# Rows of h scattered to expert slots in the shared part, then loaded as quarters and transposed by VectorE

**Profile.** The page is one execution under the profiler, slowest core; times in us unless marked ns, Lnnn a source line. Parts: engine busy times, 40 slices in busy tenths (PEclk is TensorE's granted clock), DMA queues, the critical chain, the costliest instruction groups (busy, mean ns, idle before and its releaser), DMA issues.

```text
span 900.1 us, 19256 instructions
## 1 busy us (share of the span) xinstructions
PE 876.8 (97%) x4600; PEld 772.1 (86%) x4601; DVE 473.7 (53%) x967; ACT 397.1 (44%) x699; POOL 294.7 (33%) x374
## 2 busy tenths in 40 slices
PE   5999999999999999999999999999999999999994
PEld 3888888888888888889999999999999999999993
DVE  6787797647788755533442444434443543344221
ACT  4457465434233334423543545435444544445331
POOL 1000000000004777413444444444444444544442
PEclk9899999999999999999999999999999999999997
DMA  7734464422432373336765776667567766674442
GB/s 270 249 106 137 133 210 153 152 90 92 147 102 78 105 249 103 104 94 157 168 144 113 168 177 161 136 131 173 127 127 172 169 148 139 141 182 72 77 86 36
DMA packets 55268, 125.51 MB, mean 139 GB/s; under 512 B 8832, under 2 KB 15008, under 8 KB 55232
## 3 DMA queue, kind: packets, MB, share of 16 engines
q1 hardware_dynamic: 36352, 85.51, 28.4%
q0 software_dynamic: 18592, 39.04, 24.7%
q10 hardware_dynamic: 288, 0.52, 0.2%
HBM read 97.12 MB, written 27.94 MB: 139 GB/s over the span
## 4 chain that ended last, share of the span: by engine, by line
PE 95%; DVE 2%; DMA 1%; issue 0%; ACT 0%; POOL 0%; SPq 0%; ACTq 0%; POOLq 0%
PE ps_gu L1192 19%; PE ps_gu L1194 19%; PE ps_gu L1193 19%; PE ps_sy L1192 10%; PE ps_sy L1193 10%; PE ps_sy L1194 10%; PE ps_gu L1338 3%; PE ps_sy L1320 2%; PE ps_tr L1320 2%; DMA acc_first<-in_x 1%; DMA out_rows<-y_ring,scatter_row 1%; PE ps_tr L1211 0%; PE ps_tr L1210 0%; DVE stats L650 0%; DVE acc_first L671 0%
## 5 line engine op out<-in xcount | busy, mean ns | idle before, releaser
L1192 PE MATMUL ps_gu<-weights,ht_hi 128*128 x576 | 198.3, 344 | 0.7 <-DVE act_buf L1135 0.7
L1194 PE MATMUL ps_gu<-weights,ht_lo 128*128 x576 | 186.5, 324 | 0.0
L1193 PE MATMUL ps_gu<-weights,ht_hi 128*128 x576 | 186.4, 324 | 0.0
L1449 POOL DMA_INDIRECT out_rows<-y_ring,scatter_row x72 | 114.3, 1588 | 210.4 <-ACT y_ring L589 146.4
L1129 DVE TENSOR_TENSOR at_lo<-ps_gu,at_hi 128x384 fp32r<-128x384 f32 x72 | 40.2, 558 | 265.6 <-ACT at_hi L577 265.5
L1415 POOL DMA_INDIRECT slot_rows<-payload,slot_i x64 | 70.4, 1100 | 275.5 <-DVE slot_i L928 250.1
L1192 PE MATMUL ps_gu<-sht,wsh 128*128 128x512 f32 (+1 forms) x360 | 139.5, 388 | 1.8 <-DVE sht L750 1.8
L1193 PE MATMUL ps_gu<-sht,wsh 128*128 128x512 f32 (+1 forms) x360 | 139.0, 386 | 0.0
L1194 PE MATMUL ps_gu<-sht,wsh 128*128 128x512 f32 (+1 forms) x360 | 138.9, 386 | 0.0
L589 ACT ACTIVATE y_ring<-ps_sy,scatter_row 128x512 f32<-128x512 f32 x72 | 49.5, 687 | 167.8 <-PE ps_sy L1194 114.6
L1192 PEld LDWEIGHTS ps_gu<-weights,ht_hi 128*128 128x128 f32 x576 | 108.9, 189 | 0.9 <-issue 0.9
(11 more groups left out here) (189 smaller groups left out, 1378.8 us busy)
## 6 DMA issues: line engine op xcount, KB each, us to landing
sh_stage<-in_sh SPq DMA_DIRECT2D x44, 768.0 KB, 4.5
stage<-in_gu SPq DMA_DIRECT2D x64, 352.0 KB, 4.4
stage<-in_dn SPq DMA_DIRECT2D x32, 256.0 KB
h_rows<-hn_ring SPq DMA_DIRECT2D x16, 256.0 KB, 5.4
hn_ring<-h_rows SPq DMA_DIRECT2D x48, 64.0 KB, 2.8
out_rows<-acc_first SPq DMA_DIRECT2D x12, 256.0 KB, 2.2
stage<-in_dn SPq DMA_DIRECT2D x16, 192.0 KB, 4.1
acc_first<-in_x SPq DMA_DIRECT2D x2, 1024.0 KB, 10.0
```

The costliest lines, as they stand in the source:

```text
L1192: pe.matmul(dst, lhs_hi, rhs_hi, start=start, stop=False)
L1193: pe.matmul(dst, lhs_hi, rhs_lo, start=False, stop=False)
L1194: return pe.matmul(dst, lhs_lo, rhs_hi, start=False, stop=stop)
L1449: pool.indirect_dma_start(out, bass.IndirectOffsetOnAxis(ap=scatter_row[:, b, 0:1], axis=0), y_ring[:, b, :], None, bounds_check=TOKENS + ...
```

**Old kernel.**

- time, median of 3 runs: 901.12 us (900.92 to 902.87)
- profiled execution: its time, its span: 902.89 us, 900.1 us
- TensorE matmul busy: 876.8 us (97%)
- TensorE weight load busy: 772.1 us (86%)
- VectorE busy: 473.7 us (53%)
- ScalarE busy: 397.1 us (44%)
- GpSimd busy: 294.7 us (33%)
- DMA, mean rate: 139 GB/s, 125.51 MB
- chain that ended last: TensorE 95%, VectorE 2%, DMA 1%

**Reference program.**

```python
x = x + xattn(ctx_512, layernorm(x))               # elementwise, from a rank-one sigmoid
h = layernorm(x)                                   # 2048 tokens, H = 512
probs = softmax(h @ gate_w.T)                      # 16 experts
w, idx = top_k(probs, 4); w = w / w.sum()          # 4 experts for each token
shared = (silu(h @ Ws_gate) * (h @ Ws_up)) @ Ws_down * sigmoid(h @ vec)      # inner width 1408
sparse = sum over e of combine[:, e] * ((silu(h @ Wg[e]) * (h @ Wu[e])) @ Wd[e])   # inner width 352
return x + shared + sparse
```

**Change tried.** Once the rows of h are in DRAM, the change loads all 16 row tiles back into SBUF, appends to each row its token number and its 16 combine weights (rows of 544 floats), and scatters each tile four times, once for each of a token's experts, to `sorted_rows` in DRAM (64 indirect DMAs). That tensor was filled with empty rows before (21 DMAs of 4 tiles of rows, one after each of the first slots). In the expert part SyncE loads each tile of slots as quarters, four plain DMAs with runs of 512 bytes, and VectorE transposes it (STREAM_TRANSPOSE); the gather and `transpose_h` are gone. SyncE issues a new expert's gate/up chunks and its down chunks in two successive steps. Accumulating scatters alternate between two semaphores, and one waits only for those of the tiles before its own expert's first tile and for the one two tiles back. Top-4, the counting and the slot numbers take fewer VectorE operations (doubling sums instead of one add for each tile and expert), from slot 20 to slot 29 instead of 20 to 33. The gate/up weights come in another row order.

```diff
+def load_rows(t):
+    landed = rows_a_in if t < ROWS_A else rows_b_in
+    sp.dma_start(row_of_tile(t)[:, 0:H], h_dram[t * P:(t + 1) * P, :]).then_inc(landed, 16)
+
+def load_slot_quarters(n, b):
+    at_least(sp, eturned, n - 1)
...
+    rows = sorted_dram.rearrange("(n s r) c -> n s r c", s=KC, r=P // KC)[bass.ds(n, 1), :, :, :]
+    for i in range(KC):
+        sp.dma_start(quarters[i * P // KC:(i + 1) * P // KC, b, :].rearrange("r (s f) -> r s f", s=KC),
+                     rows[:, :, :, i * P:(i + 1) * P].rearrange("o s r f -> r (o s) f")
+                     ).then_inc(equarters_in[b], 16)
...
-            with sp.Fori(0, SLOT_TILES) as n:
+            def expert_step(n, b):
+                load_slot_quarters(n + 2, b)
+                if not isinstance(n, int) or n > 0:
+                    with sp.If(walked(sp, LOAD_AT, n - 1) > 0):
+                        load_unit(walked(sp, NEXT_AT, n - 1), walked(sp, UNIT_AT, n - 1) + 2, DN_CHUNKS)
                 with sp.If(walked(sp, LOAD_AT, n) > 0):
-                    load_unit(walked(sp, NEXT_AT, n), walked(sp, UNIT_AT, n) + 2)
+                    load_unit(walked(sp, NEXT_AT, n), walked(sp, UNIT_AT, n) + 2, GU_CHUNKS)
...
+def turn_quarters(n, b):                                     # VectorE
+    dve.wait_ge(equarters_in[b], (n // 2 + 1) * (KC * 16))
+    at_least(dve, ehtlo_done, n - 1)
+    v.transpose(ht_rows[:, b, :].rearrange("p (m s r) -> p s m r", m=KC, s=KC),
+                quarters[:, b, :].rearrange("p (s f m) -> p s m f", s=KC, m=KC)).then_inc(eturned, 1)
...
                 ht_low(n + 1, (b + 1) % 2)
+                turn_quarters(n + 2, b)
                 middle(n)
...
-def transpose_h(n, b):                                       # TensorE
-    pe.wait_ge(gathered[b % 2], (n // 2 + 1) * 16)
-    at_least(pe, ehtlo_done, n - 1)
-    for k in range(KC):
-        ins = pe.transpose(ps_ht[b % 2][:, k * P:(k + 1) * P], h_ring[:, b % 2, k * P:(k + 1) * P], ident[:, :])
-    ins.then_inc(eht_done, 1)
...
                     down(n - 2, b, pe.snap(buffer_of(walked(pe, UNIT_AT, n - 2))))
-                transpose_h(n + 1, b + 1)
                 pe.wait_ge(ehtlo_done, n + 1)
...
+            for j, n in enumerate(range(0, SLOT_COLS, FILL)):  # GpSimd
+                at_least(pool, up_done, j)
+                pool.dma_start(rows_of_slots[:, n:n + FILL, :],
+                               empty_row[:, :].unsqueeze(1).to_broadcast([P, FILL, ROW_W])).then_inc(fill_out, 16)
...
+            def scatter_rows(tiles, landed):
+                for t in tiles:
+                    for k in range(TOPK):
+                        pool.indirect_dma_start(sorted_dram, bass.IndirectOffsetOnAxis(ap=slot_i[:, t, k:k + 1], axis=0),
+                                                row_of_tile(t), None, bounds_check=SLOT_COLS * P - 1).then_inc(landed, 16)
...
-                gather(n + 2, b)
```

More of the change, by code:

```diff
@@ L59 @@
 GUESS = float(0x5F3759DF)
-SLOT_COLS = SLOT_TILES + 2
+SLOT_COLS = SLOT_TILES + 4
+TOKEN_AT = H
+TAB_W = 1 + E
+ROW_W = H + 32
+ROWS_A = 10
+ROWS_B = TILES - ROWS_A
+FILL = 4
+TAB_TILES = 12
+ABOVE, BELOW = 3.0e38, -3.0e38
+PAD = TILES // 2
 BASE = {1: 0, 2: 4, 3: 8}
 ROUTER_AT = {0: 0, 1: 10, 2: 14, 3: 18}
-COUNTS_AT = 22
+COUNTS_AT = 20
+ROWS_A_AT, ROWS_B_AT = 18, 22
 WALK_AT = 34
+QUARTERS_AT = 38
+TURN_AT = 41
 UNIT0_AT = 35
 def build(nc, x, ctx_t, w_ij, bias, gate_t, sh, gu, dn, out):
-    h_dram = nc.dram_tensor("h_rows", [TOKENS + P, H], F32, kind="Internal").ap()
-    slots_dram = nc.dram_tensor("slot_rows", [SLOT_COLS * P, 2], I32, kind="Internal").ap()
+    h_dram = nc.dram_tensor("h_rows", [TOKENS, H], F32, kind="Internal").ap()
+    sorted_dram = nc.dram_tensor("sorted_rows", [SLOT_COLS * P, ROW_W], F32, kind="Internal").ap()
     x_rows = x.rearrange("b s h -> (b s) h")
@@ L87, in build @@
         rw_stage = sb("rw_stage", [P, KC, LOGITS], F32)
[L88 to L96, removed]
+        scatter_row = sb("scatter_row", [P, 2], I32)
+        walk = sb("walk", [P, 8, SLOT_COLS], I32)
+        UNIT_AT, SPLIT_AT, LOAD_AT, NEXT_AT, MORE_AT, WEIGHT_AT, EVEN_AT, ODD_AT = range(8)
         logits = sb("logits", [P, TILES, LOGITS], F32)
-        prob = sb("prob", [P, TILES, E + SENT], F32)
+        prob = sb("prob", [P, TILES, E], F32)
+        ranked = sb("ranked", [P, TILES, E + SENT], F32)
         rest = sb("rest", [P, TILES, E + SENT], F32)
@@ L105, in build @@
         cw = sb("cw", [P, TILES, E], F32)
-        count = sb("count", [P, 2, TILES, E], F32)
+        in_tile = sb("in_tile", [P, TILES, E], F32)
+        ahead = sb("ahead", [P, 2, PAD + TILES + 1, E], F32)
+        so_far = sb("so_far", [P, 3, 2, PAD + E], F32)
         before = sb("before", [P, TILES, E], F32)
[L108 to L112, removed]
+        per_e, cum_e = so_far[:, 0, :, PAD:PAD + E], so_far[:, 2, :, PAD:PAD + E]
+        first_e = sb("first_e", [P, E], F32)
         steps128 = sb("steps128", [P, E], F32)
@@ L174, in build @@
         stage = at("stage", ht_at + HT_BYTES // HT_SLOTS, [P, NCH, GU_W], F32)
+        rows_b = at("rows_b", ht_at + HT_BYTES // HT_SLOTS, [P, ROWS_B, ROW_W], F32)
+        quarters_at = ht_at + HT_BYTES // HT_SLOTS + 4 * NCH * GU_W
+        quarters = at("quarters", quarters_at, [P, 2, H], F32)
+        slot_tab = at("slot_tab", quarters_at + 8 * H, [P, SLOT_COLS * TAB_W], F32)
         rest_at = ht_at + HT_BYTES
@@ L180, in build @@
         sact = at("sact", sat_at + 4 * 4 * BLOCK, [P, 2, BLOCK], F32)
+        router_at = sat_at + 4 * 4 * BLOCK + 4 * 2 * BLOCK
+        rw_both = at("rw_both", router_at, [P, KC, P], F32R)
+        rw_hi = at("rw_hi", router_at + 4 * KC * P, [P, KC, P], F32R)
+        lg_t = at("lg_t", router_at + 8 * KC * P, [P, BLOCK], F32)
+        work = at("work", router_at, [P, SLOT_COLS * E], F32)
         def bank(name):
@@ L261, in walked, with landings, row_of_tile @@
         def walked(eng, row, n):
-            top = {NEXT_AT: E - 1, MORE_AT: MORE_TILES}.get(row, E)
+            top = {NEXT_AT: E - 1, MORE_AT: MORE_TILES, WEIGHT_AT: SLOT_COLS * TAB_W - 1}.get(row, E)
             return eng.snap(eng.value_load(walk[0:1, row, bass.ds(n, 1)], min_val=0, max_val=top))
+        def landings(eng, row, n):
+            return eng.snap(eng.value_load(walk[0:1, row, bass.ds(n, 1)], min_val=16, max_val=16 * (SLOT_COLS // 2 + 1)))
+        def row_of_tile(t):
+            return rows_a[:, t, :] if t < ROWS_A else rows_b[:, t - ROWS_A, :]
         def buffer_of(unit):
@@ L331, in load_chunk, with load_unit @@
                 sp.dma_start(sh_stage[:, s % RING, :], sh[c * P:(c + 1) * P, :]).then_inc(sh_in[s % RING], 16)
-            def load_unit(unit, n):
-                for j, (_, width, rows) in enumerate(CHUNKS):
+            def load_unit(unit, n, chunks=range(NCH)):
+                for j in chunks:
+                    _, width, rows = CHUNKS[j]
                     if j < KC:
@@ L393, in _ @@
                         store_out(t)
+                if s == ROWS_A_AT:
+                    sp.wait_ge(turned, TILES - GROUP)
+                    for q in hn_out:
+                        sp.wait_ge(q, BLOCKS * 16)
+                    for t in range(ROWS_A):
+                        load_rows(t)
+                if s == ROWS_B_AT:
+                    sp.wait_ge(up_done, 2 * SCH)
+                    for t in range(ROWS_A, TILES):
+                        load_rows(t)
                 if s == WALK_AT:
@@ L396, in _ @@
                     sp.wait_ge(up_done, (BLOCKS - 1) * SCH)
+                    sp.wait_ge(rows_b_out, ROWS_B * TOPK * 16)
                     load_unit(walked(sp, NEXT_AT, SLOT_TILES), 0)
+                if s == QUARTERS_AT:
+                    sp.wait_ge(rows_a_out, ROWS_A * TOPK * 16)
+                    load_slot_quarters(0, 0)
+                    load_slot_quarters(1, 1)
+                    for n in range(0, SLOT_COLS, TAB_TILES):
+                        load_slot_tab(n)
             load_unit(walked(sp, NEXT_AT, SLOT_TILES + 1), 1)
@@ L584, in scaled_y @@
             def scaled_y(n, b):
+                weight = walked(act, WEIGHT_AT, n)
                 act.wait_ge(edown_done, n + 1)
-                act.wait_ge(scatter_row_ready, n + 1)
-                at_least(act, scattered, n * 16)
+                if not isinstance(n, int) or n > 1:
+                    act.wait_ge(scattered[b], (n // 2 + 1) * 16)
+                    alone(act)
                 nc.scalar.activation(y_ring[:, b, :], ps_y[b][:, :], ACT.Copy,
-                                     scale=scatter_row[:, b, 1:2].bitcast(F32)).then_inc(y_ready, 1)
+                                     scale=slot_tab[:, bass.ds(weight, 1)]).then_inc(y_ready, 1)
             def step(n, b, split=None):
@@ L816, in _, with rank, make_mask @@
             lg = logits[:, :, 0:E]
-            in_tile, of_tile = count[:, 0, :, :], count[:, 1, :, :]
+            def rank(b):
+                tiles = range(b * GROUP, (b + 1) * GROUP)
+                for t in tiles:
```

(183 more changed lines are left out.)

125 lines of the change are left out of this document (50 added, 75 removed).

**Effect.** Run time went up by 11.1%.

| | before | after |
|---|---|---|
| time, median | 901.68 us (900.92 to 902.87) | 1002.42 us (999.50 to 1003.29) |
| ratio, 95% interval | | 1.1108 (1.1087 to 1.113) |
| span of the profiled execution | 900.1 us | 997.8 us |
| result of the first expert tile (y_ring) in the span | 412.1 us | 414.6 us |
| result of the last one | 890.0 us | 989.7 us |

The kernel became 11% slower, all of it in the expert part. Here is that part as a windows view of each kernel: stretch, its length, busy us (and instructions) of TensorE, weight loads, VectorE, ScalarE and GpSimd, granted clock as a share of 2.4 GHz, DMA share, GB/s. First before, then after.

What follows compares the result with a forecast made beforehand. The prediction took TensorE to bound the expert part. From 901 us it took 32 us for removed transposes and added 6 us for losses at new experts: 901 - 32 + 6 = 875 us, range 866 to 892 us.

Steps and rivals of the forecast that it cites:

- The gain from the removed transposes: Expert part: four transposes per tile, 0.44 us in TensorE's chain, go away; 72 x 0.44 = 32 us saved.
- VectorE's average load: Expert part: VectorE takes a 1.08 us transpose per tile, going from about 41% to near 60% busy, hidden on average.
- 0 to 1.5 us lost for each expert, likeliest 0.4: At about 14 new experts, quarters issued behind weight chunks delay VectorE's product; 14 x 0.4 = 6 us lost.
- The slack: At a new expert, TensorE needs VectorE's product, which waits for the quarters, about 2 us after its usual time.
- The landing: At a new expert, the next quarters are issued behind four 352 KB chunks taking about 4.7 us each to land.
- The fills and row scatters: Shared part: they add some 40 MB of writes, taken as hidden.
- the shorter routing chain: It lies beside TensorE's shared part, which never waits, and gives nothing by itself.
- The strongest way to the other side: Expert part: scatters land late or quarters stall each tile over 0.44 us; about 915 us; slower by over 0.2%: 0.09.

**Why the prediction was wrong.**

The prediction was 875 us, with 866 to 892 us as its range. The measured time is 1002.4 us.

**The main cause.** SyncE issues the quarters of tile n+2 in its step n, and behind them the weight chunks of a new expert, each of which waits for VectorE's split of that same step. The quarters of tile n+3 therefore leave SyncE only when the splits are done. That is too late: they are still on their way when VectorE wants to transpose them, and the product that TensorE needs stands behind that transpose in VectorE's order. At one expert change the splits end at 627.4 us, the quarters are issued from 628.2 us, they land at 634.9 us, VectorE is idle for 5.26 us in front of the transpose and TensorE for 4.84 us behind it. VectorE waits for quarters twice at each of 14 changes of expert, 90 us in all. With the quarters issued one step earlier, ahead of the chunks, and VectorE's order as it was, the kernel took 885.7 us: 117 us less. With the quarters as late as before and only the transpose moved behind the product and the splits, it took 898.4 us. The loss needs both: late quarters, and a product that stands behind them.

**The gain from the removed transposes was right.** The prediction took 72 x 0.44 = 32 us off TensorE's chain. A plain tile step fell from 6.73 us (mean of the alternating 6.69 and 6.78) to 6.28 us, and 0.45 x 72 is 32 us. With the early quarters and the transpose behind the product the kernel took 875.2 us, against 902.2 us before on the same chip. That this is the predicted 875 us is chance: it is another kernel, with two orders that the change doesn't have.

**VectorE's average load was right and of no use.** The prediction said that near 60% busy "on average that is hidden". In the kernel with early quarters VectorE was busy for 262 of 472 us, 56%. But in the step at a new expert the transpose stands ahead of the first split and the product: with the quarters early, moving it behind them as well took the time from 885.7 to 875.2 us.

**The step that failed: "0 to 1.5 us lost for each expert, likeliest 0.4".** The mechanism was named: quarters in program order with the chunks, product behind the quarters. Its size was wrong by a factor of over twenty. From the first tile's result (414.6 us in the span) to the last one's (989.7 us) are 71 steps in 575.2 us; 71 x 6.28 us is 446 us, so 129 us were lost, about 9 us for each of 14 experts. With the quarters one step earlier the same sum gives 462.4 - 446 = 16 us, 1.2 us for each expert: the range of 0 to 1.5 us would have held for a change that issues them in time. These things were left out of the term, or were too small in it:

- It happens twice at each expert, once behind the four gate/up chunks and once behind the three down chunks. At the expert change told above the second wait was 1.79 us for VectorE.
- The slack. The prediction had TensorE need the product only about 2 us after its usual time. With the transpose and the wait ahead of it, hardly anything of that was left: of VectorE's 5.26 us TensorE idled for 4.84.
- The landing. The quarters took 5.1 us from the last issue behind four chunks, and 1.9 us behind three. The prediction named the 4.7 us that a chunk takes to land but did not add up issue, queue and landing. With weight chunks of an eighth of the width, which leave as many packets and about half the bytes in that queue, VectorE's wait at a change was still 3.39 us and the kernel took 980.4 us in one run. So the bytes ahead are the smaller part.
- The clock. After 4.8 us of idling, TensorE worked at a granted clock of 0.50, that is 1.2 GHz, for about 4 us. Over the expert part that is 35 us: TensorE was busy for 492.9 us with the matmuls that took 458.2 us when the quarters came early. Of the 116 us between the two kernels' expert parts, 81 are idle time and 35 are the slower clock.

**The other terms.** The fills and row scatters were taken as hidden, and they were: between 30 and 396 us TensorE was busy all the time in both kernels, though the DMA engines' share rose from 0.42 to 0.76. The first expert tile's result came at 414.6 us instead of 412.1, so nothing visible came from the shorter routing chain. The expert part even starts 2.5 us later: VectorE waits 3.15 us for quarters at 402 us, and TensorE 3.60 us for the product behind it. The strongest way to the other side had the form "the quarters stall each tile", 915 us; the loss came at expert changes, about 9 us at each, and not as 0.44 us at each tile.

**What to carry to other kernels.**

When a transfer moves from one queue to another, follow the program order of the engine that now issues it, and look at the worst step, not the plain one: every wait ahead of it in that program delays the request, whatever buffers are free. Issue the small, urgent load before the large ones that wait for a consumer; here that was one line in the loop and one load ahead of it, with no more buffers. And on the consumer's side, keep an operation that may wait for a DMA behind the one that the bottleneck needs.

**What the runs showed of the hardware.**

A stall of TensorE costs more than its length. One of 4.8 us was followed by about 4 us at half the clock (granted 0.50), and over the whole expert part 81 us of additional idle time came with 35 us of slower matmuls. The DMA engines moved 260 GB/s through the shared part, at a share of 0.76, without a wait on TensorE. In the expert part their share was 0.67 at 146 GB/s in the kernel that took 885.7 us; the mean rate was not what cost the 117 us, though for 4 us at an expert change, with quarters queued behind weight chunks, the share was 0.97.
